# Gathered keys turned two groups at a time, with a second copy of the turned queries on the upper partitions

### What is the reference?

```python
x = x + 0.5 * ffn(layernorm(x))
# attention; every token keeps its 64 nearest keys and the 32 best of the others (96 in all)
I = where(local, inf, relu(q_i @ k_i) . idx_w); I = where(causal, -inf, I)
idx = top_k(I, 96)
key_r = rotate((x @ W_kr)[idx], angle(rank))
scores = (q_c . (c_kv @ W_uk)[idx] + q_r . key_r) * scale        # 8 heads
x = x + softmax(scores) @ (c_kv @ W_uv)[idx] @ W_out
x = x + 0.5 * ffn(layernorm(x))
```

### What does the change do?

Two groups of gathered keys are turned by one transpose: a pair is 128 partitions x 128 values, and comes out with the even group on partitions 0 to 63 and the odd group on 64 to 127. `GT` is 128 partitions high and half as long. A matmul takes its two operands from the same partitions, so the odd groups need the queries on 64 to 127 as well: ScalarE's queue issues, once per tile, a DMA from `QT` to `QT_odd` after the two copies that fill `QT`, and TensorE waits for it ahead of a tile's far scores.

```diff
-        GT = sb("GT", [64, GROUPS * 128], F32)
+        GT = sb("GT", [128, GROUPS // 2 * 128], F32)
+        QT_odd = sb("QT_odd", [128, 128, HEADS], F32)
...
# ScalarE, p == 4, after the two copies into QT
+                        act.wait_ge(a_emptied, A_AT[("QT", n, 1)] + 1)
+                        act.dma_start(QT_odd[64:128, :, :], QT[0:64, :, :]).then_inc(odd_loaded, 16)
...
-                        for q in (2 * chunk, 2 * chunk + 1):
-
-                            empty(("GT", tile, q), GT[:, q * 512:(q + 1) * 512], ring(("GT", tile, q))[0:64, :])
+                        empty(("GT", tile, chunk), GT[:, chunk * 512:(chunk + 1) * 512], ring(("GT", tile, chunk))[:, :])
...
# TensorE, scores(i, p)
-                o = ra(("S", i, p), ("GT", i, 2 * p + 1) if p >= 2 else ("QT", i, 1))
+                if far:
+                    pe.wait_ge(odd_loaded, 16 * (i + 1))
+                o = ra(("S", i, p), ("GT", i, p) if p >= 2 else ("QT", i, 1))
...
                         for g in range(4):
-                            at = (4 * blk_no + g) * 128
+                            at = (2 * blk_no + g // 2) * 128
+                            rows = slice(64 * (g % 2), 64 * (g % 2) + 64)
                             last = pe.matmul(o[32 * g:32 * g + 32, k * w + WIN:(k + 1) * w],
-                                             q[0:64, 32 * g:32 * g + 32], GT[:, at:at + 128],
+                                             (q_odd if g % 2 else q)[rows, 32 * g:32 * g + 32], GT[rows, at:at + 128],
                                              start=False, stop=True)
...
# TensorE, gathered_turned(n, p)
-                for g in range(2):
-                    o = ra(("GT", n, 2 * p + g))
-                    for k in range(4):
-                        last = pe.transpose(o[0:64, 128 * k:128 * k + 128], G[n % 2][:, 8 * p + 4 * g + k, :], ident)
-                    last.then_inc(a_filled, 1)
+                o = ra(("GT", n, p))
+                for k in range(4):
+                    pair = G[n % 2][:, 8 * p + 2 * k:8 * p + 2 * k + 2, :].rearrange("p g d -> p (g d)")
+                    last = pe.transpose(o[:, 128 * k:128 * k + 128], pair, ident)
+                last.then_inc(a_filled, 1)
```

More of the change, by code:

```diff
@@ L723, in plan @@
             for tile, chunk in turned(i, p):
-                a_tasks += [("GT", tile, 2 * chunk + g) for g in range(2)]
+                a_tasks.append(("GT", tile, chunk))
     a_tasks.append(("ctx", NT - 1, PAIRS_B - 1))
@@ L830, in attn_phase @@
         g_rotated = sem("g_rotated")
+        odd_loaded = sem("odd_loaded")
         q_rotated = sem("q_rotated")
@@ L1344, in scores @@
                 b, tile = place(i)
-                o = ra(("S", i, p), ("GT", i, 2 * p + 1) if p >= 2 else ("QT", i, 1))
+                if far:
+                    pe.wait_ge(odd_loaded, 16 * (i + 1))
+                o = ra(("S", i, p), ("GT", i, p) if p >= 2 else ("QT", i, 1))
                 for k in range(2):
                     blk_no = 2 * p + k
-                    q = QT[:, blk_no * BLK:(blk_no + 1) * BLK, :].rearrange("c t h -> c (t h)")
+                    q, q_odd = (s[:, blk_no * BLK:(blk_no + 1) * BLK, :].rearrange("c t h -> c (t h)")
+                                for s in (QT, QT_odd))
                     if far:
```

### What does the profiler show before the change?

How to read it: one execution, slowest core, us unless ns; L and a number is a source line. 1 busy time by engine, 2 the same in 40 slices (tenths; PEclk the granted TensorE clock), 3 DMA queues, 4 the chain that set the end, 5 groups by cost and what they waited for, 6 DMA issues and landing times. The chain is left out here.

```text
span 1171.1 us, 26665 instructions
## 1 busy us (share of the span) xinstructions
PE 1095.4 (94%) x8622; PEld 887.7 (76%) x8622; DVE 978.3 (84%) x1896; ACT 690.0 (59%) x1773; POOL 578.1 (49%) x953
## 2 busy tenths in 40 slices
PE   5999999999887789999999999999958999999998
PEld 4788888888665568788878788878757888888886
DVE  7799999999847778888888888873267999999997
ACT  5555555555445575756666677566755555555554
POOL 4233343434127477776768687787632233333331
PEclk9999999999966589999999999999959999999999
DMA  2577777676302101111111110100004667777773
GB/s 58 104 153 146 155 142 155 143 155 143 82 20 70 37 23 41 35 29 41 41 41 41 40 42 21 59 24 23 5 19 89 143 150 148 150 148 152 146 154 88
DMA packets 83161, 101.11 MB, mean 86 GB/s; under 512 B 57280, under 2 KB 70784, under 8 KB 75136
## 3 DMA queue, kind: packets, MB, share of 16 engines
q1 hardware_dynamic: 82016, 99.41, 38.2%
q10 hardware_dynamic: 1056, 0.52, 0.2%
HBM read 97.40 MB, written 2.51 MB: 85 GB/s over the span
## 5 line engine op out<-in xcount | busy, mean ns | idle before, releaser
L355 ACT ACTIVATE silu_f<-bank 128x512 f32<-128x512 f32 x264 | 158.2, 599 | 241.2 <-PE bank L528 239.6
L245 POOL CAST whi_f<-raw_f 128x256 fp32r<-128x256 f32 (+1 forms) x132 | 75.5, 572 | 356.8 <-issue 266.7
L526 PE MATMUL bank<-xhi_f,whi_f 128*128 128x512 f32 x528 | 209.6, 397 | 6.6 <-DVE act_f L446 5.2
L528 PE MATMUL bank<-xhi_f,wlo_f 128*128 128x512 f32 x528 | 209.2, 396 | 0.0
L527 PE MATMUL bank<-xlo_f,whi_f 128*128 128x512 f32 x528 | 208.2, 394 | 0.0
L466 DVE TENSOR_TENSOR alo_f<-act_f,ahi_f 128x512 fp32r<-128x512 f32 x264 | 199.4, 755 | 0.4
L461 DVE TENSOR_TENSOR act_f<-gated_f,mask_f 128x512 f32<-128x512 f32 x256 | 181.9, 711 | 17.6 <-DVE gated_f L449 5.9
L449 DVE TENSOR_TENSOR gated_f<-silu_f,bank 128x512 f32<-128x512 f32 x256 | 174.5, 682 | 14.0 <-PE bank L528 10.8
L364 ACT ACTIVATE ahi_f<-act_f 128x512 fp32r<-128x512 f32 x264 | 165.1, 625 | 13.6 <-DVE act_f L446 6.7
L1372 PE MATMUL bank<-ctab,hot 128*128 128x128 f16 x2048 | 128.9, 221 | 9.6 <-DVE G L1280 7.2
L1372 PEld LDWEIGHTS bank<-ctab,hot 128*128 128x128 f16 x2048 | 117.8, 99 | 21.5 <-issue 11.9
(11 more groups left out here) (187 smaller groups left out, 2008.5 us busy)
## 6 DMA issues: line engine op xcount, KB each, us to landing
mask_f<-mask_dram_f SPq DMA_DIRECT2D x124, 512.0 KB, 5.6
idxb<-idx_dram SPq DMA_DIRECT2D x30, 512.0 KB, 3.7
raw_f<-n_ffn_expert_gate_k_dram SPq DMA_DIRECT2D x64, 64.0 KB, 5.8
raw_f<-in_ffn_expert_up_k_dram SPq DMA_DIRECT2D x64, 64.0 KB, 5.5
raw_f<-n_ffn_expert_down_k_dram SPq DMA_DIRECT2D x64, 64.0 KB, 5.1
cwin<-cpad SPq DMA_DIRECT2D x80, 16.0 KB, 2.0
mask_dram_f<-weightT_f SPq DMA_DIRECT2D x4, 256.0 KB, 3.1
out_dram<-xs SPq DMA_DIRECT2D x4, 256.0 KB, 2.7
```

The lines of the kernel that those rows point to most:

```text
L355: act_e.activation(silu[m % 2][:, :], gate_ps[m % 2][:, :], ACT.Silu).then_inc(silu_done, 1)
L526: pe.matmul(out, whi[slot][:, i, :], hi, start=first, stop=False)
L528: return pe.matmul(out, wlo[slot][:, i, :], hi, start=False, stop=last)
```

### How fast was the old version?

| | |
|---|---|
| time, median of 3 | 1169.79 us (1169.74 to 1170.25) |
| the profiled execution | 1172.89 us, its span 1171.1 us |
| TensorE matmuls, busy | 1095.4 us (94%) |
| VectorE | 978.3 us (84%) |
| ScalarE | 690.0 us (59%) |
| GpSimd | 578.1 us (49%) |

### Did it help?

Run time went up by 1.1%.

The changed kernel is slower: 1181.72 us, median of 7 runs (1176.04 to 1185.51), against 1169.74 us; the ratio is 1.0113 with a 95% interval of 1.0084 to 1.0142. All of it arises in the attention: the last addition of the attention's output starts at 857.4 us of the span before and at 870.0 us after, and from there to the end of the span both take 313.7 us (1171.1 - 857.4 and 1183.7 - 870.0). In both, ScalarE's first copy into `QT` starts at 371.3 us. (The two profiled executions took 1172.89 and 1185.51 us, 3 and 4 us above the medians.)

What follows compares the result with a forecast made beforehand. The prediction took TensorE to bound the attention stage (about 430 to 850 us): 26 us saved, less 7 for copy stalls and 4 for VectorE, gives 15 us, so 1169.8 - 15 = 1155 us, range 1146 to 1165 us.

Steps and rivals of the forecast that it cites:

- 26 us leave TensorE: Attention, TensorE: four transposes instead of eight per chunk of gathered keys, 60 x 4 x 0.11 us, take 26 us off.
- VectorE takes back 4 us of them: Attention stretches with VectorE busy 27.75 of 30 us: TensorE has little to gain there, so 4 us are lost.
- The copy costs 7 us, all of it stalls: Once per tile, 256 KB copy before the next tile's far scores: stalls of 5 + 6 us less what is absorbed, 7 us.
- The three last tiles: Attention's last three tiles, without index scores between: slack near 1.3 us against a 3.1 us copy, stalls of about 2 us each.
- The tiles with half the index scores: About five attention tiles: slack near 2.5 us against a 3.1 us copy, stalls of about 1 us each.
- ScalarE's copies off the path: Attention, ScalarE: it loses one of two copies per chunk, claimed to be off the path; no time counted for it.
- Alternating rows might stop overlapping: Some 120 far blocks' score matmuls lose about 0.2 us each, 24 us; kernel about 1175 us; chance of slower 0.05.

### Why was the prediction wrong?

The prediction was 1155 us, faster by 15 us; measured were 1181.72 us, slower by 12 us (ratio 1.0113). The main cause is the copy of the turned queries. With the change in place but the copy made only for the first tile, the kernel took 1160.57 us (0.9941); with the copy and its wait added to the old kernel alone, it took 1188.21 us (1.0186). The copy costs 20 to 22 us in either kernel, the rest of the change brings 7 us. The prediction was 26 us saved, less 7 us for the copy, less 4 us taken back by VectorE; in the same terms it was 25 us saved, 20 us for the copy and 18 us that never reached the time.

- **"26 us leave TensorE": right as work.** Eight transposes with 64 columns of weights took 0.88 us, four with 128 columns take 0.47 us, 0.41 us in each of 60 chunks, 25 us.
- **"VectorE takes back 4 us of them": mis-sized, 18 us.** Of the 25 us only 7 us reached the time with one copy. The mean busy share (27.75 of 30 us for VectorE) looked as if there was room; but in the first two steps of each tile VectorE works without a gap, and its additions to `G`, which free the gather's banks, stand in the queue between passes over the scores. TensorE, arriving earlier, waited longer: 4.0 us for `G` before, 10.8 us with one copy, between 440 and 850 us. With half the passes of the picks left out, but five still in the first step, the distance between old and new transposes stayed at 6.9 us; with those five spread over three steps it was 13.6 us (12 us by the ratios). The place in the queue is thus 4 to 7 of the 18 us. TensorE's wait for ScalarE's copy of the turned softmax weights grew with one copy as much as that for `G`, between 465 and 750 us from 1.1 to 6.1 us (`G`: from 3.7 to 9.1 us); that this chain holds back the rest is not shown by a run of its own.
- **"The copy costs 7 us, all of it stalls": the step that failed most, as it cost 20 to 22 us and two of its costs were not seen.** The stalls themselves were 9.2 us in five waits, near the forecast. The three last tiles, forecast at 2 us each, had 0.95, 1.89 and 3.04 us, together 5.9 us. The tiles with half the index scores were forecast at five times 1 us. There were four of them: three had 0.45 us or less, as the copy just fitted into their slack, and one had 2.88 us. So the sum of the stalls came near in part by luck. In the tile of the 2.88 us the copy landed 5.5 us after its issue instead of the usual 2.9 us. It was issued 0.5 us behind an index broadcast of 512 KB. With the copies issued by SyncE, eight that followed such a broadcast at 0.4 us landed after 5.5 to 5.7 us, and those with no broadcast in the 2 us before them after 2.8 to 3.0 us, so it is the broadcast just ahead that delays a copy. The Trainium skill, page "DMA: Bandwidth & Descriptors", section "Anatomy of one DMA — SWDGE (gpsimd) path", fits for DMAs issued by GpSimd 2.0 us plus the bytes at 436 GB/s, by which 256 KB would take an estimated 2.6 us; the trace, with ScalarE as the issuer, has 2.9 us as the median, near it, and 5.5 us in that tile.
- **Not seen, the issue on ScalarE.** The wait for its own two copies and the issue put 0.62 us between two pieces of ScalarE's work where there had been 0.07 us, once in each tile, just ahead of what releases the index scores. The prediction had called ScalarE's copies off the path and put the issue at nothing without a reason. With the copies issued by ScalarE and read by nobody the kernel took 1168.91 us (ratio 1.0009), with copies of the same size issued by SyncE, though many of them later, 1162.09 us (0.9957): 6 us.
- **Not seen, the clock.** Between 440 and 850 us the granted clock was 1.00 in every window before; in the changed kernel, around the stall that ended at 695 us, it was 0.76 and then 0.90 over 10 us each, 0.83 in the window of the stall of 1.89 us, and 0.94 and 0.89 around that of 3.04 us. Together that is (0.24 + 0.10 + 0.17 + 0.06 + 0.11) x 10 = 6.8 us, an estimate of what the lower clock took in that execution. With the five waits filled by idle transposes it stayed at 1.00 from 760 to 850 us and from 690 to 710 us, and the kernel took 1174.28 us, 6 us less than the changed one. Not every fall hangs on the copy: two more, 0.83 from 530 to 540 us and 0.85 from 740 to 750 us, lie behind no stall for it, the second right behind a wait of 2.58 us for `G`. The Trainium skill, page "TensorE: Matmul & The Clock Gate", section "Part 4: PE-mode transpose", says that transposes do not count as activity of the engine in the same way; by that the fill should have held nothing. Here the clock stayed up with 24 transposes in 2.78 us where it fell with an idle 2.88 us, and the measurement decides.
- **"Alternating rows might stop overlapping": named as the way to a slower kernel, and not what happened.** The products with the mask that begin the two blocks of a pair start 0.74 us apart in the median before and after, between 440 and 850 us (for one, at 693.90 and 694.64 us before, at 639.79 and 640.53 us after), so a block keeps its pace.

Added up in ratios, from one run to the next: the new transposes -0.0059, the issue on ScalarE +0.0052, the traffic +0.0016, the wait of TensorE +0.0104, of which the lower clock about 0.0048: together +0.0113, or 13 us (12 us between the medians).

### What carries over to other kernels?

Taking work off the busiest engine pays in full only where no other engine's queue fixes its pace; look in a single period for an operation of the other engine that starts at the same distance from the period's start whatever the busy one does, and expect the saved time to turn up as waits there. A copy that feeds the next stage has three prices beside its bytes: the issuing engine's queue, the latency in the periods that have no other work to hide it, and the clock that TensorE loses while it stands. Look for the shortest period, not the typical one, look at what else is issued just ahead of the copy, and issue it from an engine whose next work nobody waits for.

### What did the runs show of the hardware that was not expected?

- Giving TensorE useless work in a wait made the kernel faster: 76 idle transposes in five waits, 6 us less. The row after an idle 2.88 us took 0.35 us, after the filled wait 0.26 us.
- The clock also fell without any stall as long as these: with the five waits filled, it was 0.89 and 0.94 in the windows 520 to 550 and 550 to 580 us, and with one copy in all 0.94 from 700 to 730 us. What set that off stays open.
- A copy of 256 KB on chip lands 2.8 to 3.1 us after its issue in most tiles (the first one, at 372 us, after 6.7 us). Issued 0.4 to 0.5 us behind an index broadcast of 512 KB it took 5.3 to 5.7 us, from ScalarE's queue and from SyncE's alike; 1.0 us behind one 5.0 us, and 1.6 us behind one 3.8 to 4.0 us. Once, in the old kernel with the copy, it took 3.8 us with no broadcast in the 8 us before it; why stays open.
- A pair of 64-column groups turned by one transpose costs about what one group did: four transposes with 128 columns of weights took 0.47 us, eight with 64 took 0.88 us.
